# Output projection of a gated delta rule layer in float32 without high and low parts

## What was changed

- The output projection multiplies `xt` by `wo_raw`, both in float32, with one product per value head and chunk instead of three. The casts and subtractions that made the parts (`wo_split_high`, `wo_split_low`, `x_low`) and their tiles are gone.
- `values` stores the values negated (scale -1), so that the first chunk's `y` reads them from `vt`, without the copy in `res`.
- The first chunk's copies of the state and the output are done by ScalarE and no longer by VectorE.
- `ORDER`, `START` and `TAIL` are written anew: the same stages, without the removed ones, in another order on every engine. Their 300 lines are not shown.

```diff
-        wo = sb("wo", [128, 2, R, H], f32r)
...
-        xt = sb("xt", [128, 2, NU, C], f32r)
+        xt = sb("xt", [128, NU, C])
...
             def load_wout(b, _):
-                wo_low.wait(sp, b - 1, 1)
+                out_mm.wait(sp, b - 1, 2)
...
             def y(b, n):
-                pe.wait_ge(res_ready.sem, res_ready.at(b, n + 1))
                 if n == 0:
+                    pe.wait_ge(vt_ready.sem, vt_ready.at(b, 2))
                     pe.wait_ge(inv_ready.sem, inv_ready.at(b, 2))
                     y_ready.wait(pe, b - 1, NC)
+                else:
+                    pe.wait_ge(res_ready.sem, res_ready.at(b, n))
                 for h in range(R):
-                    last = nc.tensor.matmul(ks_at[:, h * D:(h + 1) * D], u32[b % 2][:, unit(n, h), :], res[:, h, :],
+                    given = res[:, h, :] if n else vt[b % 2][:, 0, h, :]
+                    last = nc.tensor.matmul(ks_at[:, h * D:(h + 1) * D], u32[b % 2][:, unit(n, h), :], given,
                                             start=True, stop=True)
...
             def out_product(b, g):
-                pe.wait_ge(xt_low.sem, xt_low.at(b, g + 1))
+                pe.wait_ge(xt_ready.sem, xt_ready.at(b, g + 1))
                 if g == g0:
-                    pe.wait_ge(wo_low.sem, wo_low.at(b, 1))
+                    pe.wait_ge(wo_in.sem, wo_in.at(b, 16))
...
-                passes = [(h, px, pw) for h in range(R) for px, pw in ((0, 0), (0, 1), (1, 0))]
                 for i, n in enumerate(range(chunks(b, g).start, chunks(b, g).stop)):
-                    for j, (h, px, pw) in enumerate(passes):
-                        last = nc.tensor.matmul(out_bank[:, i * H:(i + 1) * H], xt[:, px, unit(n, h), :],
-                                                wo[:, pw, h, :], start=(j == 0), stop=(j == len(passes) - 1))
+                    for h in range(R):
+                        last = nc.tensor.matmul(out_bank[:, i * H:(i + 1) * H], xt[:, unit(n, h), :], wo_raw[:, h, :],
+                                                start=(h == 0), stop=(h == R - 1))
...
-                nc.scalar.activation(vt[a % 2][:, :, h, :], four(turn_bank[V0 + h]), ACT.Copy).then_inc(vt_ready.sem, 1)
+                nc.scalar.activation(vt[a % 2][:, :, h, :], four(turn_bank[V0 + h]), ACT.Copy, scale=-1.0).then_inc(vt_ready.sem, 1)
...
+            def first_state(b, n):
+                if n:
+                    return
+                act.wait_ge(upd_mm.sem, upd_mm.at(b, 1))
+                qs_mm.wait(act, b - 1, 3)
+                nc.scalar.activation(st[:, :, :].rearrange("p h d -> p (h d)"), upd_at, ACT.Copy).then_inc(st_ready.sem, 1)
+
+            def first_output(b, n):
+                if n:
+                    return
+                act.wait_ge(intra_mm.sem, intra_mm.at(b, 1))
...
+                nc.scalar.activation(xo[:, 0, :, :].rearrange("p h d -> p (h d)"), qs_at, ACT.Copy).then_inc(o_ready.sem, 1)
...
-            def wo_split_high(b, _):
-                ve.wait_ge(wo_in.sem, wo_in.at(b, 16))
-                out_mm.wait(ve, b - 1, 2)
-                nc.vector.tensor_copy(wo[:, 0, :, :], wo_raw[:, :, :]).then_inc(wo_high.sem, 1)
...
             def residual(b, n):
-                if n == 0:
+                if n == 1:
                     ve.wait_ge(vt_ready.sem, vt_ready.at(b, 2))
-                    y_mm.wait(ve, b - 1, NC)
-                    nc.vector.tensor_scalar(res[:, :, :], vt[b % 2][:, 0, :, :], -1.0, None, ALU.mult).then_inc(res_ready.sem, 1)
-                    return
...
-                                                          op0=ALU.mult, op1=ALU.subtract)
+                                                          op0=ALU.mult, op1=ALU.add)
...
-            def x_low(b, g):
-                ve.wait_ge(xt_ready.sem, xt_ready.at(b, g + 1))
-                out_mm.wait(ve, b - 1, 2 if b == LAST else g + 1)
-                nc.vector.scalar_tensor_tensor(out=xt[:, 1, units(b, g), :], in0=by_unit(o_turn_bank, b, g), scalar=nwt,
-                                               in1=xt[:, 0, units(b, g), :], op0=ALU.mult, op1=ALU.subtract)\
-                    .then_inc(xt_low.sem, 1)
...
-            def wo_split_low(b, _):
-                pool.wait_ge(wo_high.sem, wo_high.at(b, 1))
-                nc.gpsimd.tensor_tensor(wo[:, 1, :, :], wo_raw[:, :, :], wo[:, 0, :, :], ALU.subtract).then_inc(wo_low.sem, 1)
```

More of the change, by code:

```diff
@@ L87 @@
 ORDER = (
[L88 to L107, removed]
@@ L113 @@
[L113 to L117, removed]
@@ new lines @@
+    + at(-1, ("y", 3), ("out", 3)) + at(0, ("resid", g0), ("resid", g1)) + at(1, ("system", g0)) + at(0, ("u_copy", 4))
+    + at(-1, ("y_copy", 3), ("low", g0)) + at(0, ("p_mm", 5)) + at(-1, ("o_turn", g0)) + at(0, ("fix", g0))
+    + at(2, ("mask_row", g1)) + at(-1, ("low", g1), ("x_copy", g0), ("load_wout", 0)) + at(1, ("split_low", 0), ("attn", g0))
+    + at(-1, ("q_part", 3), ("qs_mm", 3)) + at(0, ("fix", g1), ("t_mm", 5), ("u_mm", 5)) + at(-1, ("out_mm", g0))
+    + at(1, ("system", g1), ("split_low", 1)) + at(0, ("resid_mm", g0)) + at(-1, ("intra_mm", 3)) + at(1, ("turn", Q))
@@ new lines @@
+    + at(2, ("conv", K, 1)) + at(0, ("diagonal", g1)) + at(-2, ("o_norm", g1)) + at(2, ("conv", K, 2)) + at(3, ("column", g0))
+    + at(2, ("conv", K, 3)) + at(0, ("y_copy", 0), ("update_mm", 0)) + at(1, ("silu", V0)) + at(0, ("residual", 1))
+    + at(1, ("z", g1), ("p", 1)) + at(3, ("split_high", 0)) + at(1, ("p_mm", 0)) + at(0, ("intra_mm", 0)) + at(1, ("silu", V1))
+    + at(5, ("load_rows", 0)) + at(2, ("conv", Q, 1)) + at(1, ("split_low", 2)) + at(-1, ("added", g1)) + at(2, ("tap", K))
+    + at(0, ("state", 0)) + at(-1, ("o_turn", g1)) + at(2, ("project", Q)) + at(0, ("out", 0)) + at(-1, ("x_copy", g1))
@@ new lines @@
+    + at(0, ("ks_mm", 1)) + at(3, ("column", g1)) + at(0, ("state", 1)) + at(2, ("tap", Q)) + at(1, ("p", 2), ("t_mm", 0))
+    + at(0, ("out", 1), ("residual", 2)) + at(1, ("t_copy", 0), ("vt", 0), ("u_copy", 0)) + at(2, ("conv", Q, 2))
+    + at(1, ("turn", V0)) + at(2, ("silu", K)) + at(0, ("kw", 0)) + at(-1, ("gate", g0)) + at(0, ("q_part", 1))
+    + at(3, ("split_high", 1)) + at(1, ("p", 3)) + at(0, ("y_copy", 1), ("qs_mm", 1)) + at(1, ("p_mm", 1))
+    + at(2, ("conv", Q, 3)) + at(0, ("y", 1), ("state", 2)) + at(1, ("t_copy", 1), ("u_mm", 0)) + at(-1, ("out_mm", g1))
@@ new lines @@
+    + at(1, ("u_copy", 1), ("t_mm", 1), ("u_mm", 1)) + at(0, ("update_mm", 1)) + at(1, ("vt", 1), ("p_mm", 2))
+    + at(0, ("intra_mm", 1)) + at(1, ("t_copy", 2), ("turn", V1)) + at(0, ("ks_mm", 2)) + at(3, ("split_high", 2))
+    + at(-1, ("o_rnorm", g0)) + at(1, ("t_mm", 2), ("u_copy", 2), ("rnorm", K)) + at(0, ("o_square", g0), ("qs_mm", 2))
+    + at(3, ("mask_row", g0)) + at(2, ("conv", V0, 1)) + at(1, ("p", 4), ("u_mm", 2))
+    + at(0, ("y", 2), ("y_copy", 2), ("residual", 3)) + at(2, ("squares", K)) + at(-1, ("o_norm", g0)) + at(1, ("p_mm", 3))
@@ L151 @@
[L151 to L159, removed]
@@ L175 @@
-    ("conv", 2, K, 3), ("column", 4, 1), ("t_mm", 1, 1), ("update_mm", 0, 1), ("conv", 2, Q, 1), ("u_mm", 1, 1),
-    ("intra_mm", 0, 1), ("p_mm", 1, 2), ("turn", 1, V1), ("low", 1, 0), ("key_tokens", 2, 0), ("state", 0, 1),
-    ("wo_split_low", 0, 0), ("ks_mm", 0, 2), ("t_mm", 1, 2), ("p", 1, 2), ("u_copy", 1, 3), ("out", 0, 1), ("turn", 2, K),
-    ("residual", 0, 2), ("u_mm", 1, 2), ("y", 0, 2), ("split_high", 3, 0), ("p", 1, 3), ("load_rows", 4, 0),
-    ("split_high", 0, 0), ("conv", 2, Q, 2), ("gate", 0, 0), ("conv", 2, Q, 3), ("split_high", 0, 2), ("state", 0, 2),
@@ L189 @@
[L189 to L192 removed]
+    ("presets",), ("mask_row", 0, 0), ("warm", 0), ("g_ba",), ("g_soft", 0), ("project", 0, K), ("conv", 0, K, 1), ("g_exp", 0),
@@ new lines @@
+    ("project_z", 0, 1), ("t_first", 0, 1), ("z", 0, 0), ("rounded", 0, 0), ("attn", 0, 1), ("project", 1, K), ("p", 0, 0),
+    ("rounded", 0, 1), ("project", 1, Q), ("z", 0, 1), ("p_mm", 0, 0), ("t_mm", 0, 0), ("tap", 1, K), ("column", 1, 1),
+    ("conv", 1, K, 1), ("u_mm", 0, 0), ("mask_row", 1, 0), ("kw", 0, 0), ("tap", 1, Q), ("t_copy", 0, 0), ("p_mm", 0, 1),
+    ("turn", 0, V0), ("t_mm", 0, 1), ("silu", 0, V1), ("u_mm", 0, 1), ("p_mm", 0, 2), ("rnorm", 0, Q), ("column", 2, 0),
+    ("u_copy", 0, 0), ("conv", 1, Q, 1), ("vt", 0, 0), ("rnorm", 1, K), ("load_raw", 1, 0), ("low", 0, 0), ("p", 0, 1),
@@ new lines @@
+    ("turn", 0, V1), ("t_copy", 0, 1), ("t_mm", 0, 2), ("u_copy", 0, 1), ("u_mm", 0, 2), ("turn", 1, K), ("load_rows", 1, 0),
+    ("silu", 1, K), ("vt", 0, 1), ("low", 0, 1), ("t_copy", 0, 2), ("u_copy", 0, 2), ("conv", 1, K, 2), ("p_mm", 0, 3),
+    ("conv", 1, K, 3), ("project", 1, V0), ("p", 0, 2), ("t_mm", 0, 3), ("u_mm", 0, 3), ("p_mm", 0, 4), ("project", 1, V1),
+    ("split_low", 1, 2), ("squares", 1, K), ("t_copy", 0, 3), ("u_copy", 0, 3), ("conv", 1, Q, 2), ("load_rows", 2, 0),
```

(95 more changed lines are left out.)

257 lines of the change are left out of this document (107 added, 150 removed).

## What the kernel has to compute

```python
qkvz = (hidden_states @ W_qkvz).reshape(B, S, NK, 2 * DK + 2 * R * DV)
conv = sum((xp[:, j:j + S, :] * conv_weight[:, j] for j in range(KCONV)))
mixed = jax.nn.silu(conv)
T = solve_triangular(eye - M, jnp.broadcast_to(eye, M.shape), lower=True)
def step(state, inp):
    q_i, k_i, v_i, kcd_i, g_i, dm_i = inp
    attn = jnp.where(lower_incl, jnp.einsum('bhik,bhjk->bhij', q_i, k_i) * dm_i, 0.0)
    vn = v_i - jnp.einsum('bhik,bhkv->bhiv', kcd_i, state)
    inter = jnp.einsum('bhik,bhkv->bhiv', q_i * jnp.exp(g_i)[..., None], state)
    out = inter + jnp.einsum('bhij,bhjv->bhiv', attn, vn)
    state = state * jnp.exp(g_last)[..., None, None] + ...
x = core * jax.nn.silu(z)
x = x * jax.lax.rsqrt(jnp.mean(x * x, axis=-1, keepdims=True) + EPS) * norm_weight
return x.reshape(B, S, VD) @ W_out
```

## Where the time went without the edit

| | before |
|---|---|
| median of 3 runs | 572.0 us (571.4 to 572.75) |
| profiled execution, its own time | 573.26 us |
| its span on the slowest core (core 4) | 571.5 us |
| spans of the 8 cores | 566.3 to 571.5 us |
| PE busy | 537.3 us (94%), 5719 matmul records |
| PEld (weight load, overlaps PE) | 477.4 us (84%) |
| DVE (VectorE) busy | 502.2 us (88%) |
| ACT (ScalarE) busy | 438.5 us (77%) |
| POOL (GpSimd) busy | 377.4 us (66%) |
| granted TensorE clock, mean of core 4 | 0.990 |

### One profiled run, no edit

How to read it: one execution, slowest core, us unless ns; L and a number is a source line. 1 busy time by engine, 2 the same in 40 slices (tenths; PEclk the granted TensorE clock), 3 DMA queues, 4 the chain that set the end, 5 groups by cost and what they waited for, 6 DMA issues and landing times.

```text
span 571.5 us, 15810 instructions; the slowest of 8 cores (566.3 to 571.5 us)
## 1 busy us (share of the span) xinstructions
PE 537.3 (94%) x5719; PEld 477.4 (84%) x5719; DVE 502.2 (88%) x1026; ACT 438.5 (77%) x1227; POOL 377.4 (66%) x450
## 2 busy tenths in 40 slices
PE   7698999999999999999999999999999999998996
PEld 5576788888898889888898989888888988897795
DVE  2887989898899999799999889999989898986675
ACT  2478899878779896968987787998687797856463
POOL 2128897585877678585858766785848482637574
PEclk9879999999999999999999999999999999999999
DMA  7223233211110222030113203030100000000001
GB/s 172 72 64 115 87 112 96 91 58 56 29 70 16 93 94 93 20 93 21 57 38 109 84 14 93 20 95 20 56 20 3 20 2 2 21 1 20 2 2 38
DMA packets 11324, 31.03 MB, mean 54 GB/s; under 512 B 1392, under 2 KB 4464, under 8 KB 11248
## 3 DMA queue, kind: packets, MB, share of 16 engines
q1 hardware_dynamic: 11104, 29.96, 17.0%
q10 hardware_dynamic: 144, 0.07, 0.0%
HBM read 29.43 MB, written 0.59 MB: 53 GB/s over the span
## 4 chain that ended last, share of the span: by engine, by line
PE 79%; ACT 9%; DVE 5%; issue 4%; DMA 2%; SPq 0%; POOLq 0%; POOL 0%; DVEq 0%; ACTq 0%
PE ps L680 15%; PE ps L702 7%; PE ps L861 7%; PE ps L835 5%; PE ps L809 5%; PE ps L719 4%; PE ps L740 4%; PE ps L751 4%; PE ps L822 4%; PE ps L794 4%; PE ps L762 3%; PE ps L768 3%; PE ps L800 3%; PE ps L892 3%; PE ps L778 2%
## 5 line engine op out<-in xcount | busy, mean ns | idle before, releaser
L1173 DVE SCALAR_TENSOR_TENSOR conv<-ps,par,conv 128x510 f32<-128x510 f32 (+2 forms) x192 | 141.2, 743 | 2.3 <-ACT conv L961 1.5
L680 PE MATMUL ps<-xb,wb 128*128 128x512 f32 x360 | 98.3, 408 | 0.1
L1221 DVE CAST_PREDICATED pl<-maskpar,ps 128x512 f16<-128x512 uint16 x96 | 67.6, 704 | 12.6 <-PE ps L751 11.7
L1015 ACT ACTIVATE t<-ps 128x512 f16<-128x512 f32 x96 | 57.9, 603 | 19.9 <-PE ps L762 18.2
L680 PEld LDWEIGHTS ps<-xb,wb 128*128 128x128 f32 x360 | 63.4, 189 | 11.4 <-issue 0.6
L1457 POOL TENSOR_TENSOR xo<-xo,zs 128x512 f32<-128x512 f32 (+1 forms) x34 | 41.9, 1232 | 34.2 <-DVE xo L1275 32.4
L1392 POOL TENSOR_TENSOR wb<-wraw,wb 128x512 fp32r<-128x512 f32 x45 | 57.3, 1284 | 9.0 <-DVE wb L1161 9.0
L961 ACT ACTIVATE conv<-ps,par 128x512 f32<-128x512 f32 x64 | 44.3, 693 | 21.4 <-PE ps L680 17.1
L1019 ACT ACTIVATE u<-ps 128x512 f16<-128x512 f32 x96 | 57.6, 600 | 3.6 <-PE ps L768 2.0
L861 PE MATMUL ps<-wo,xt 128*128 128x256 f32 x384 | 53.5, 288 | 0.0
L1397 POOL TENSOR_TENSOR wo<-wo_raw,wo 128x512 fp32r<-128x512 f32 x16 | 20.5, 1280 | 47.7 <-DVE wo L1166 47.7
(11 more groups left out here) (167 smaller groups left out, 1561.7 us busy)
## 6 DMA issues: line engine op xcount, KB each, us to landing
wraw<-in_Wqkvz SPq DMA_DIRECT2D x15, 768.0 KB, 5.0
decays<-rows_scratch SPq DMA_DIRECT2D x15, 512.0 KB, 3.7
wo_raw<-in_W_out SPq DMA_DIRECT2D x16, 256.0 KB, 2.7
ff_raw<-in_WdownT SPq DMA_DIRECT2D x1, 1024.0 KB, 8.4
ff_raw<-in_WupT SPq DMA_DIRECT2D x1, 1024.0 KB, 5.2
ff_raw<-in_WgateT SPq DMA_DIRECT2D x1, 1024.0 KB, 4.9
wraw<-in_Wqkvz SPq DMA_DIRECT2D x3, 256.0 KB, 10.1
xo<-in_xT SPq DMA_DIRECT2D x1, 512.0 KB, 6.2
```

Source lines behind the costliest of these rows:

```text
L680: last = nc.tensor.matmul(proj_bank[c][:, :], wb[a % 2][:, pw, k, c * D:(c + 1) * D], xb[:, px, k * S:(k + 1) * S], start=(i == 0), stop=( ...
L1015: nc.scalar.activation(halves(t16_, l, 0), packed(t_bank, l), ACT.Copy).then_inc(t_ready.sem, 1)
L1173: nc.vector.scalar_tensor_tensor(out=conv[c][:, back:S], in0=proj_bank[c][:, 0:S - back], scalar=tap(c, back, a), in1=conv[c][:, back:S], ...
L1221: nc.vector.copy_predicated(halves(pl[l], l, 0), mask[:, None, :, :].broadcast_to([128, NU, C // (4 << l), 2 << l]), packed(p_bank, l)).th ...
```

## Expected

The prediction took TensorE to bound the kernel: 572.0 us, plus 9 of projection work, less 6.5 of steady idle time, less 1 at the first and last heads, gives 573.5 us, range 565 to 582 us.

## On the chip

The edit cost 1.8% of the run time.

The changed kernel takes 582.95 us (median of 4 runs, 582.4 to 583.9), the kernel before 572.1 us in the same session. The ratio is 1.018, 95% interval 1.015 to 1.021: slower by 10.8 us, outside of the predicted range of 565 to 582 us.

A forecast was written before the change was run, and what follows sets the result against it.

The forecast's parts named there:

- TensorE bounds the kernel: Steady stretches: TensorE busy 96.8 and 97.9 of each 100 us, VectorE 94 behind it; only about 13 us left to regain.
- so TensorE gains about 9 us of work: Output projection: 128 float32 products at 489 ns, 62.6 us, replace 53.5 us of three-part products, nearly all on the path.
- The idle time falls from 13 us to 6 or 7: Steady part, 80 to 520 us: relieved neighbours take waits away from TensorE, counted as 6.5 us less.
- The first and last heads, 1 us: Where the chain through the chunks is exposed, lost VectorE steps of 0.4 to 0.7 us save perhaps 1 us in all.

## Review

### Why the prediction was wrong

The forecast was 573.5 us, the sum of 9 us more work for TensorE, 6.5 us less idle time in the steady part and 1 us at the ends. Measured were 582.95 us, with 572.1 before.

- **TensorE bounds the kernel: right.** It is busy for 97.8 to 98.5 of each 100 us after. VectorE was to lose 51 us of work and GpSimd 20; their busy times fell by 30 and 21 us (VectorE's records overlap one another, so their sum is more than its busy time). All that this could give back was TensorE's idle time, which fell by 6.6 us.
- **Main cause: the output projection in float32, about 7 us of the 10.8.** With the old order and the float32 projection alone (and a second buffer for the raw weights) the kernel took 579.3 us, 7.2 more than before. In the new order, with two buffers, it took 581.9 us in float32 and 575.6 with three fp32r products of the same rounded operands in place of each float32 one (without the low parts and the work of making them). A float32 product of 128 x 256 takes two records 216 ns apart, 432 ns; the three fp32r records stand 117 ns apart, 351 ns. The forecast priced a float32 product at 489 ns, read from the Gram products as busy time, and the three parts at 418 ns. Both were too high, as busy time counts overlaps, but their difference, 9 us for all products, was right for TensorE's busy time: it grew by 9.4 us with the projection alone. The kernel lost less, as TensorE's idle time fell by 3.5 us at the same time. The Trainium skill, "FP8 and Floating Point Precision", section "TensorE Precision Notes", counts four passes for true float32. The trace agrees: two records of 216 ns for 256 columns are two passes each (an estimate: 256 columns at 2.4 GHz are 107 ns).
- **The step that failed: "so TensorE gains about 9 us of work".** Its busy time grew by 17.2 us. The sum counted the line that changed and took all others as they were, though the order of all stages was new; it put the order's cost to TensorE at nothing, without a reason. Beyond the 9.4 us of the projection, 7.8 us more of busy time came with the rest of the change. These come from the crossings into float32 products.
- **What the crossings cost.** A first float32 record after 16-bit ones of 64 columns stands about 80 ns further from the second (193 against 112 ns), after 16-bit ones of 128 columns about 55. The new order has 224 crossings into stages of float32 products instead of 112 (and 306 instead of 236 into 32-bit stages of any kind). The extra distances, those at transposes included, sum to 18.6 us in the changed kernel and to 10.8 us in the old order with the same float32 projection, 7.8 us more. (Beside the fp32r projection the rest of the change adds 8.2 us of busy time and 5.4 us of extra distances, so there some 3 us are not accounted for.) With six stages per head moved so that 72 crossings disappear, 60 of them into float32 products, and no work changed, the extra distances are 14.3 us and TensorE's busy time is 4.0 us less, and the changed kernel took 578.2 us, 4 to 5 less. The new order paid for part of this with less idle time, so that the rest of the change cost 2.6 to 3.5 us of the kernel's time, and the single buffer for the raw weights about 1 us. That the crossings cost TensorE this time is shown; that the negated values and the moved copies cost nothing by themselves was not tried apart from the order.
- **The idle time falls from 13 us to 6 or 7: right**, from 12.8 to 6.7 us between 80 and 520 us. But its price was hidden, as the profile counts the longer first distances as busy time. Not all cuts between stages were needed for it: with the six stages moved together, TensorE's idle time stayed at 27.4 us, as in the changed kernel (27.6).
- **The first and last heads, 1 us: about half.** TensorE's idle time before 80 us is 13.2 us in both, behind 520 us it fell from 8.2 to 7.8 us.
- **The range** left 8.5 us above the forecast. It had no term for a cost of the new order inside TensorE's busy time, and the 7.8 us of that term, with 1 us less of idle time given back than forecast, are more than the room that was left. The chance for slower was the largest, but 0.52 was low with TensorE at 97% and its work growing.

### What to carry to other kernels

Where one engine is busy for 97% of the time, price the change on that engine first; 50 us less on its neighbours and a new order took 6.6 us of its idle time away, while 128 products in float32 put 9.4 us of busy time on it and the crossings of the order 7.8. Price matmuls by the distance between starts in an undisturbed run of them, not by busy time per record. An order of stages is part of TensorE's work: keep 16-bit stages together and float32 stages together, and count the crossings from 16-bit stages to float32 products before and after a new order (here 112 and 224), since the profile shows their cost as busy time and no wait names it. Leave out of the count the crossings into fp32r stages, which cost nothing more here. When a converted copy of a tile is dropped, its raw buffer lives longer, and the queue of loads must be ordered or buffered for that: with the projection alone in float32 and the old order, a single buffer cost 68 us (647.3 against 579.3 us).
